# A recurrence with attention in a transformer kernel: three gate instructions with product, scale and sum in one, and another order of waits

## Chip, cores and metric

One Trainium2 chip, one core. The metric is the device time of one execution in microseconds, read as the median of the runs.

## Reference

The program is a stack of blocks on x of shape (2, 512, 128), each added to x: cross attention with slots, mixtures of experts, a recurrence, transformer layers, a ternary feed-forward. The change touches only the recurrence. With H = 128, S = 77 context rows `enc_hiddens`, and both batch rows:

```python
def step(h, x_t):
    hid = jnp.broadcast_to(h[:, None, :], (Bn, Sn, Hn))
    combined = jnp.concatenate([hid, enc_hiddens], axis=2)
    score = jnp.tanh(jnp.einsum('bsk,kh->bsh', combined, W_att))
    score = jnp.einsum('bsh,h->bs', score, V_att[:, 0])
    attn = jax.nn.softmax(score, axis=-1)
    context = jnp.einsum('bs,bsh->bh', attn, enc_hiddens)
    inp = jnp.concatenate([x_t, context], axis=1)
    gz, gr, gh = jnp.split(inp @ Wi + b, 3, axis=1)
    rz, rr, rh = jnp.split(h @ Uh, 3, axis=1)
    z = jax.nn.sigmoid(gz + rz)
    r = jax.nn.sigmoid(gr + rr)
    hh = jnp.tanh(gh + r * rh)
    h_new = z * h + (1.0 - z) * hh
    return (h_new, h_new)
```

It is scanned over 512 positions, each of which needs the state of the one before.

## The kernel before

The features (128) lie on the partitions. Ahead of the loop, `gru_stage` multiplies the context rows with the weights of the three gates into `encg` (128 x 3 x 2 x 77) and x with its gate weights into `gx`. What is left for a step is the attention, whose weights then mix the 77 columns of `encg` directly.

The loop runs over 512 positions t and in each over the two batch rows c = 0, 1, called lanes here. The two lanes are independent; they share the engines, and the order on each engine is written out by hand. A lane's step on the engines, in order:

- TensorE: `attend` (L926) adds the state's change `dh` into `att` in PSUM; `recur` (L934) adds to the gates r and z in PSUM; after the tanh, `scores` makes a rough score in bf16 (L943) and the exact one (L944); `recur_candidate` (L938) adds the candidate's part and signals `gates`.
- ScalarE: `tanh` (L962) of the 77 columns; `exp` (L967) with the sum as accumulator output; `candidate`, with the tanh of r and z (L972, `tzr`) and the candidate's tanh (L975, `cand`).
- VectorE: `top` (L1002), the negative maximum of the rough scores; `mix`, with the reciprocal of the sum (L1006), three weighings (L993: the product of 77 columns of `encg` and `e`, with the sum over them as accumulator output in `mac`), and two small instructions (L997), `zr` (two columns) and `in` (one), that multiply with 1/sum and add the PSUM column of the gates; `update` (L1021, `dh`).
- GpSimd: `omz` (L1044), 1 - z, and `h` (L1048), the new state into `hist`.

`exp` of one lane is written behind `candidate` of the other on ScalarE; `top` of one lane behind `mix` of the other, and `update` of the other behind that `top`, on VectorE:

```python
for t in range(T):
    tanh(0, t)
    if t:
        candidate(1, t - 1)
    exp(0, t)
    tanh(1, t)
    candidate(0, t)
    exp(1, t)
```

Each engine and lane has one semaphore. `Steps` names the points by their order on the engine: `st.sem(name, c)` counts one up, `st.at(name, c, t)` is the value at which `name` of step t is done. A VectorE instruction that reads the result of another one waits for it as for another engine.

Of the kernel before, what the change touches and what calls it, by code (L numbers as in the profile page):

```python
# [9 lines left out]
ALU = mybir.AluOpType  # L10
# [5 lines left out]
B, T, D, S = 2, 512, 128, 77  # L16
NT = B * T
P = 128
# [789 lines left out]
def gru_stage(k, w):  # L808

    nc, ps = k.nc, k.ps  # L810
    with ExitStack() as ctx:
        def sb(name, shape, dt=F32):
            return ctx.enter_context(nc.sbuf_tensor("g_" + name, shape, dt))
# [3 lines left out]
        encg = sb("encg", [P, 3, B, S])  # L817
# [6 lines left out]
        dh = [sb(f"dh{i}", [P, B]) for i in range(2)]  # L824
        th, e = sb("th", [P, B, S]), sb("e", [P, B, S])
        used = sb("used", [P, B, 3, S])
        ntop, esum, sinv = sb("ntop", [P, B]), sb("esum", [P, B]), sb("sinv", [P, B])
        mac = sb("mac", [P, B, 3])
        zr, tzr = sb("zr", [P, B, 2]), sb("tzr", [P, B, 2])
        hin, hh = sb("hin", [P, B]), sb("hh", [P, B])  # L830
        omz = sb("omz", [P, B])
        warm = sb("warm", [P, T], BF16)

        with ExitStack() as pctx:
# [4 lines left out]
            @block.tensor  # L839
            def _(pe):  # L840
                for c in range(B):
                    nc.tensor.matmul(ps[:, 4 * c, 0:S], w["att_e"], k.ctxT[:, c], start=True, stop=True).then_inc(*pre.sem("encp", c))
                for g in range(3):
                    for c in range(B):
                        if g:
                            pe.wait_ge(*pre.at(f"c{g - 1}_s", c))
                        nc.tensor.matmul(ps[:, 4 * c + 1, 0:S], w["wic"][:, g * D:(g + 1) * D], k.ctxT[:, c],
                                         start=True, stop=True).then_inc(*pre.sem(f"c{g}", c))
                for g in range(3):
                    for c in range(B):  # L850
                        if g >= 2:
                            pe.wait_ge(*ev.at(("ax" if c else "gx") + str(g - 2)))
                        nc.tensor.matmul(ps[:, 4 * c + 2 + g % 2], w["wix"][:, g * D:(g + 1) * D], k.xn[:, c],
                                         start=True, stop=True).then_inc(*pre.sem(f"g{g}", c))
                pe.wait_ge(*pre.at("encp_s", 0))
                pe.wait_ge(*ev.at("identb"))
                for i in range(12):
                    nc.tensor.matmul(ps[:, 0], identb[:], warm[:], start=True, stop=True)
# [24 lines left out]
            def _(dve):  # L883
# [8 lines left out]
                for g in range(3):  # L892
# [4 lines left out]
        SPAN = P  # L897
# [5 lines left out]
        gates = [ps[:, 4 * c + 2, 0:3 * SPAN].rearrange("p (g n) -> p g n", n=SPAN) for c in range(B)]  # L903
        plain = [ps[:, 4 * c + 2, 3 * SPAN:3 * SPAN + 1] for c in range(B)]

        st = Steps(k, "g", 2, pe="att rough score gates", act="tanh exp tzr cand",
                   dve="top sinv r z zr hm in dh", pool="omz h")
        summed = k.semaphore("g_summed")
        with nc.Block() as block:
            @block.tensor  # L910
# [45 lines left out]
            @block.scalar  # L956
            def _(act):
                A = nc.scalar.activation

                def tanh(c, t):  # L960
                    act.wait_ge(*st.at("att", c, t))
                    A(th[:, c], att[c], ACT.Tanh).then_inc(*st.sem("tanh", c))  # L962

                def exp(c, t):
                    act.wait_ge(*st.at("score", c, t))
                    act.wait_ge(*st.at("top", c, t))
                    A(e[:, c], score[c], ACT.Exp, bias=ntop[:, c:c + 1], accum_out=esum[:, c:c + 1])\  # L967
                        .then_inc(*st.sem("exp", c))

                def candidate(c, t):  # L970
                    act.wait_ge(*st.at("zr", c, t))
                    A(tzr[:, c], zr[:, c], ACT.Tanh, scale=0.5).then_inc(*st.sem("tzr", c))  # L972
                    act.wait_ge(*st.at("in", c, t))
                    act.wait_ge(*st.at("tzr", c, t))
                    A(hh[:, c:c + 1], plain[c], ACT.Tanh, bias=hin[:, c:c + 1], scale=tzr[:, c, 1:2])\  # L975
                        .then_inc(*st.sem("cand", c))

# [8 lines that stand above are left out]
                candidate(1, T - 1)  # L986

            @block.vector
            def _(dve):
                V = nc.vector  # L990

                def weigh(name, g, c):
                    V.scalar_tensor_tensor(out=used[:, c, g], in0=encg[:, g, c], scalar=1.0, in1=e[:, c], op0=ALU.mult, op1=ALU.mult,  # L993
                                           accum_out=mac[:, c, g:g + 1]).then_inc(*st.sem(name, c))

                def fma(name, c, out, a, scalar, b):
                    V.scalar_tensor_tensor(out=out, in0=a, scalar=scalar, in1=b, op0=ALU.mult, op1=ALU.add)\  # L997
                        .then_inc(*st.sem(name, c))

                def top(c, t):  # L1000
                    dve.wait_ge(*st.at("rough", c, t))
                    V.tensor_reduce(ntop[:, c:c + 1], rough[c], AX, ALU.max, negate=True).then_inc(*st.sem("top", c))  # L1002

                def mix(c, t):
                    dve.wait_ge(*st.at("exp", c, t))
                    V.reciprocal(sinv[:, c:c + 1], esum[:, c:c + 1]).then_inc(*st.sem("sinv", c))  # L1006
                    weigh("r", 1, c)
                    weigh("z", 0, c)
                    dve.wait_ge(*st.at("gates", c, t))
                    dve.wait_ge(*st.at("z", c, t))  # L1010
                    fma("zr", c, zr[:, c], mac[:, c, 0:2], sinv[:, c:c + 1], gates[c][:, 0:2, t % SPAN])
                    weigh("hm", 2, c)
                    dve.wait_ge(*st.at("hm", c, t))
                    fma("in", c, hin[:, c:c + 1], mac[:, c, 2:3], sinv[:, c:c + 1], gates[c][:, 2, t % SPAN:t % SPAN + 1])

                def update(c, t):
                    if t:
                        dve.wait_ge(*st.at("h", c, t - 1))
                    dve.wait_ge(*st.at("omz", c, t))
                    dve.wait_ge(*st.at("cand", c, t))  # L1020
                    V.scalar_tensor_tensor(out=dh[1 - t % 2][:, c:c + 1], in0=hh[:, c:c + 1], scalar=hist[:, c, t:t + 1],  # L1021
                                           in1=omz[:, c:c + 1], op0=ALU.subtract, op1=ALU.mult).then_inc(*st.sem("dh", c))

                for t in range(T):
                    if t:
                        mix(1, t - 1)
                    top(0, t)
                    if t:
                        update(1, t - 1)
                    mix(0, t)  # L1030
                    top(1, t)
                    update(0, t)
                mix(1, T - 1)
                update(1, T - 1)
                for c in range(B):
                    dve.wait_ge(*st.at("h", c, T - 1))
                    V.tensor_tensor(k.x[:, c], k.x[:, c], hist[:, c, 1:T + 1], ALU.add).then_inc(summed, 1)
                dve.wait_ge(summed, B)
# [1410 lines left out]
def layer2_stage(k, w):  # L2449
    norm_stage(k, "n2")  # L2450
    gru_stage(k, w)
# [173 lines left out]
```

## Time and profile before

| | us |
|---|---|
| median of 3 runs | 4559.13 (4556.88 to 4564.08) |
| the profiled execution | 4555.23 |
| its span, first to last instruction | 4553.4 |
| busy: TensorE, VectorE, ScalarE, GpSimd | 3742.8, 2845.1, 2234.7, 707.3 |
| mean granted TensorE clock, as a share of full speed | 0.931 |

The span holds eight stages one after another; the recurrence is the third. A share of busy time over the whole span says little on one of them, so the rows further down are from inside the recurrence. How to read them: a row of the timeline gives the start in us from the span's start, the time taken, engine, line, operation, the tile written and the tiles read, the count, and, in brackets, how long the engine sat idle before it and who ended that. A row of grouped instructions gives the count, the busy time and the mean of one in ns, then the idle time of the engine just before all of them. "PEld" is TensorE's loading of weights, "ACT" ScalarE, "DVE" VectorE. "DVEq" and "ACTq" are the engines' queues, where a wait that doesn't ride on an instruction is an instruction by itself. An instruction with an accumulator output shows as two rows, the second one a read of the accumulator.

### The profile page before, as it was taken

What the parts mean: (1) busy time and instruction counts of PE and PEld (TensorE: products, weight loads), DVE (VectorE), ACT (ScalarE), POOL (GpSimd) and SP (SyncE); (2) the same over time, 40 slices, a digit from 0 to 9 for tenths busy, and PEclk for the clock granted to TensorE, in tenths of its full rate; (3) what the DMA queues carried; (4) which work ended last, traced back from release to release, by engine and by line L of the source; (5) the groups of instructions that cost most, each with busy time, mean ns of one, the idle gap of its engine ahead of it and who ended that gap; (6) DMA issues with size and microseconds to landing.
All of it is one profiled execution on the core that took longest, in us unless ns stands there. A gap on an engine that the chain in (4) does not pass through costs nothing. (4 is left out here: it accounts for less than half of the span.)

```text
span 4553.4 us, 70928 instructions
## 1 busy us (share of the span) xinstructions
PE 3742.8 (82%) x20207; PEld 2115.2 (46%) x20268; DVE 2845.1 (62%) x13500; ACT 2234.7 (49%) x6560; POOL 707.3 (16%) x2308
## 2 busy tenths in 40 slices
PE   7877777777777777777799999678888888888868
PEld 2366666666666666666533234322333333333222
DVE  3467777777777777777654554546666666666534
ACT  5345555555555555555533334214555555555423
POOL 0312222222222222222230000300000001000002
PEclk8999999999999999999999999768888888888879
DMA  0100000000000000000101000011111111111000
GB/s 9 56 1 2 1 1 1 1 2 1 1 1 1 1 2 1 1 1 1 36 1 37 1 1 1 22 56 45 45 58 45 57 58 45 58 53 51 31 30 5
DMA packets 48789, 93.75 MB, mean 21 GB/s; under 512 B 11296, under 2 KB 31792, under 8 KB 48144
## 3 DMA queue, kind: packets, MB, share of 16 engines
q1 hardware_dynamic: 48400, 89.22, 6.1%
q8 instruction: 164, 2.69, 0.2%
q14 instruction: 225, 1.84, 0.1%
HBM read 72.88 MB, written 15.39 MB: 19 GB/s over the span
## 5 line engine op out<-in xcount | busy, mean ns | idle before, releaser
L926 PE MATMUL ps<-g_dh,w_p 128*128 128x77 f32 x2032 | 454.1, 305 | 445.0 <-DVE g_dh L1021 444.7
L2257 ACT ACTIVATE t_ex<-ps 128x1024 f32<-128x1024 f32 (+1 forms) x480 | 471.8, 1021 | 571.2 <-PE ps L2204 557.6
L934 PE MATMUL ps<-g_dh,w_p 128*128 128x128 f32 x4064 | 668.2, 286 | 0.0
L993 DVE SCALAR_TENSOR_TENSOR g_used<-g_encg,g_e 128x77 f32<-128x77 f32 x3072 | 626.4, 229 | 1.9 <-issue 1.4
L926 PEld LDWEIGHTS ps<-g_dh,w_p 128*128 128x128 f32 x2032 | 303.9, 189 | 638.3 <-DVE g_dh L1021 637.6
L2352 DVE TENSOR_REDUCE t_ncol<-ps 128x1 f32<-128x512 f32 x768 | 486.2, 682 | 154.0 <-PE ps L2177 153.4
L934 PEld LDWEIGHTS ps<-g_dh,w_p 128*128 128x128 f32 x4064 | 540.1, 193 | 0.0
L962 ACT ACTIVATE g_th<-ps 128x77 f32<-128x77 f32 x1024 | 241.5, 236 | 606.7 <-PE ps L926 606.7
L1021 DVE SCALAR_TENSOR_TENSOR g_dh<-g_hh,g_hist,g_omz 128x1 f32<-128x1 f32 x1024 | 224.3, 219 | 386.1 <-ACT g_hh L975 385.7
L975 ACT ACTIVATE g_hh<-ps,g_hin,g_tzr 128x1 f32<-128x1 f32 x1024 | 359.9, 351 | 213.7 <-DVE g_hin L997 213.4
L938 PE MATMUL ps<-g_dh,g_uhh 128*128 128x129 f32 x2032 | 439.0, 298 | 0.0
L944 PE MATMUL ps<-g_th,g_vrep 128*128 128x77 f32 x2048 | 437.1, 295 | 0.0
L2177 PE MATMUL ps<-t_kst,t_qst 96*128 96x512 bf16 x768 | 304.2, 461 | 79.3 <-DVE t_ncol L2352 59.1
L1048 POOL TENSOR_TENSOR g_hist<-g_hist,g_dh 128x1 f32<-128x1 f32 x1024 | 244.8, 239 | 751.5 <-DVE g_dh L1021 751.5
L967 ACT ACTIVATE g_e<-ps,g_ntop 128x77 f32<-128x77 f32 x1024 | 325.0, 317 | 12.0 <-DVE g_ntop L1002 7.4
L1044 POOL TENSOR_SCALAR g_omz<-g_tzr 128x1 f32<-128x1 f32 x1024 | 194.8, 190 | 828.5 <-ACT g_tzr L972 828.5
L944 PEld LDWEIGHTS ps<-g_th,g_vrep 128*128 128x128 f32 x2048 | 321.6, 197 | 0.8
L938 PEld LDWEIGHTS ps<-g_dh,g_uhh 128*128 128x128 f32 x2032 | 310.1, 193 | 0.0
L997 DVE SCALAR_TENSOR_TENSOR g_zr<-g_mac,g_sinv,ps 128x2 f32<-128x2 f32 x1024 | 222.1, 217 | 120.6 <-DVE g_used L993 3.8
L993 DVE DVE_READ_ACCUMULATOR g_used<-g_encg,g_e 128x1 f32 x3072 | 251.8, 82 | 0.5
L1002 DVE TENSOR_REDUCE g_ntop<-ps 128x1 f32<-128x77 f32 x1024 | 236.9, 231 | 15.4 <-PE ps L943 15.3
L997 DVE SCALAR_TENSOR_TENSOR g_hin<-g_mac,g_sinv,ps 128x1 f32<-128x1 f32 x1024 | 220.3, 215 | 37.0
(486 smaller groups left out, 5731.3 us busy)
## 6 DMA issues: line engine op xcount, KB each, us to landing
t_qst<-t_turn_q SPq DMA_DIRECT2D x288, 96.0 KB
t_kst<-t_turn_k SPq DMA_DIRECT2D x144, 96.0 KB
t_turn_q<-t_part SPq DMA_DIRECT2D x24, 384.0 KB, 2.5
t_turn_k<-t_part SPq DMA_DIRECT2D x12, 384.0 KB, 3.3
t_wf<-in_t_wf SPq DMA_DIRECT2D x6, 514.5 KB, 5.5
m_experts<-in_experts SPq DMA_DIRECT2D x1, 3072.0 KB, 12.9
t_wa<-in_t_wa SPq DMA_DIRECT2D x6, 448.0 KB, 3.6
t_wx<-in_t_wx SPq DMA_DIRECT2D x6, 448.0 KB, 4.3
```

What stands on the lines that cost most here:

```text
L926: M(att[c], w["att_h"], moved(c, t, S), start=False, stop=True, skip_group_check=True).then_inc(*st.sem("att", c))
L934: return M(gates[c][:, g], w["uh"][:, g * D:(g + 1) * D], moved(c, t, SPAN), start=False, stop=False, skip_group_check=True)
L938: M(ps[:, 4 * c + 2, 2 * SPAN:3 * SPAN + 1], uhh[:], moved(c, t, SPAN + 1), start=False, stop=True, skip_group_check=True).then_inc(*st.se ...
L944: M(score[c], vrep[:], th[:, c], start=True, stop=True, skip_group_check=True).then_inc(*st.sem("score", c))
L967: A(e[:, c], score[c], ACT.Exp, bias=ntop[:, c:c + 1], accum_out=esum[:, c:c + 1])\
L975: A(hh[:, c:c + 1], plain[c], ACT.Tanh, bias=hin[:, c:c + 1], scale=tzr[:, c, 1:2])\
L993: V.scalar_tensor_tensor(out=used[:, c, g], in0=encg[:, g, c], scalar=1.0, in1=e[:, c], op0=ALU.mult, op1=ALU.mult, accum_out=mac[:, c, g: ...
L997: V.scalar_tensor_tensor(out=out, in0=a, scalar=scalar, in1=b, op0=ALU.mult, op1=ALU.add)\
L1048: nc.gpsimd.tensor_tensor(hist[:, c, t + 1:t + 2], hist[:, c, t:t + 1], dh[1 - t % 2][:, c:c + 1], ALU.add)\
L2177: M(ps[:, at], qst[0:SHIFT_ROW, c, h, t * P:(t + 1) * P], kst[0:SHIFT_ROW, c, h], start=True, stop=True)\
L2257: A(ex[0:kw, slot[pf, c, l, n]], ps[0:kw, at:at + 2], ACT.Exp, scale=SCALE).then_inc(*st.sem(f"{pf}e{n}", c))
L2352: V.tensor_reduce(ncol[:, c, n % TT, n // TT:n // TT + 1], ps[:, at], AX, ALU.max, negate=True)\
```

## The change

Three edits, all in `gru_stage`. The three weighings and the two small instructions become three instructions, `gate`, in the order r, z, in. Each forms the product of 77 columns, multiplies it with 1/sum (`scale`, a pointer to one value per partition in SBUF), and sums over the columns starting from the PSUM column of its gate (`scalar`, a pointer into PSUM). So they wait for the reciprocal and for `gates` before the first of them, and `mac` is gone. The tanh of r and z waits for `z`. And the waits of `exp`, `candidate` and `update` are written in another order, with the wait for the previous `h` left out in `update`.

```diff
         st = Steps(k, "g", 2, pe="att rough score gates", act="tanh exp tzr cand",
-                   dve="top sinv r z zr hm in dh", pool="omz h")
+                   dve="top sinv r z in dh", pool="omz h")
...
                 def exp(c, t):
+                    act.wait_ge(*st.at("top", c, t))
                     act.wait_ge(*st.at("score", c, t))
-                    act.wait_ge(*st.at("top", c, t))
...
                 def candidate(c, t):
-                    act.wait_ge(*st.at("zr", c, t))
+                    act.wait_ge(*st.at("z", c, t))
                     A(tzr[:, c], zr[:, c], ACT.Tanh, scale=0.5).then_inc(*st.sem("tzr", c))
+                    act.wait_ge(*st.at("tzr", c, t))
                     act.wait_ge(*st.at("in", c, t))
-                    act.wait_ge(*st.at("tzr", c, t))
...
-                def weigh(name, g, c):
-                    V.scalar_tensor_tensor(out=used[:, c, g], in0=encg[:, g, c], scalar=1.0, in1=e[:, c], op0=ALU.mult, op1=ALU.mult,
-                                           accum_out=mac[:, c, g:g + 1]).then_inc(*st.sem(name, c))
-
-                def fma(name, c, out, a, scalar, b):
-                    V.scalar_tensor_tensor(out=out, in0=a, scalar=scalar, in1=b, op0=ALU.mult, op1=ALU.add)\
-                        .then_inc(*st.sem(name, c))
+                def gate(name, g, c, t, out):
+                    V.tensor_tensor_reduce(out=used[:, c, g], in0=encg[:, g, c], in1=e[:, c], scale=sinv[:, c:c + 1],
+                                           scalar=gates[c][:, g, t % SPAN:t % SPAN + 1], op0=ALU.mult, op1=ALU.add,
+                                           accum_out=out).then_inc(*st.sem(name, c))
...
                     V.reciprocal(sinv[:, c:c + 1], esum[:, c:c + 1]).then_inc(*st.sem("sinv", c))
-                    weigh("r", 1, c)
-                    weigh("z", 0, c)
+                    dve.wait_ge(*st.at("sinv", c, t))
                     dve.wait_ge(*st.at("gates", c, t))
-                    dve.wait_ge(*st.at("z", c, t))
-                    fma("zr", c, zr[:, c], mac[:, c, 0:2], sinv[:, c:c + 1], gates[c][:, 0:2, t % SPAN])
-                    weigh("hm", 2, c)
-                    dve.wait_ge(*st.at("hm", c, t))
-                    fma("in", c, hin[:, c:c + 1], mac[:, c, 2:3], sinv[:, c:c + 1], gates[c][:, 2, t % SPAN:t % SPAN + 1])
+                    gate("r", 1, c, t, zr[:, c, 1:2])
+                    gate("z", 0, c, t, zr[:, c, 0:1])
+                    gate("in", 2, c, t, hin[:, c:c + 1])

                 def update(c, t):
-                    if t:
-                        dve.wait_ge(*st.at("h", c, t - 1))
+                    dve.wait_ge(*st.at("cand", c, t))
                     dve.wait_ge(*st.at("omz", c, t))
-                    dve.wait_ge(*st.at("cand", c, t))
```

## Rows read from the trace of the kernel before

**Rows 1.** Waits that are instructions: count, ns min/median/max, first and last start

```profile
L1010 DVEq EVENT_SEMAPHORE  x1024: 21/21/21, 256.3 to 2258.8; - x171
...
L974 ACTq EVENT_SEMAPHORE  x1024: 17/17/17, 256.8 to 2259.3; - x171
```

**Rows 2.** Timeline of ScalarE, a little over one turn: start us, us, instruction

```profile
1211.54 0.35 ACT L975 ACTIVATE g_hh<-ps,g_hin,g_tzr 128x1 f32<-128x1 f32 x1 [0.20 <-DVE g_hin L997]
1211.79 0.32 ACT L967 ACTIVATE g_e<-ps,g_ntop 128x77 f32<-128x77 f32 x1
1212.00 0.20 ACT L967 ACTIVATION_READ_ACCUMULATOR g_e<-ps,g_ntop 128x1 f32 x1
1212.79 0.24 ACT L962 ACTIVATE g_th<-ps 128x77 f32<-128x77 f32 x1 [0.59 <-PE ps L926]
1213.06 0.20 ACT L972 ACTIVATE g_tzr<-g_zr 128x2 f32<-128x2 f32 x1
1213.47 0.35 ACT L975 ACTIVATE g_hh<-ps,g_hin,g_tzr 128x1 f32<-128x1 f32 x1 [0.20 <-DVE g_hin L997]
1213.72 0.32 ACT L967 ACTIVATE g_e<-ps,g_ntop 128x77 f32<-128x77 f32 x1
```

**Rows 3.** Timeline of VectorE in the same turn

```profile
1212.03 0.22 DVE L1021 SCALAR_TENSOR_TENSOR g_dh<-g_hh,g_hist,g_omz 128x1 f32<-128x1 f32 x1 [0.38 <-ACT g_hh L975]
1212.23 0.16 DVE L1006 RECIPROCAL g_sinv<-g_esum 128x1 f32<-128x1 f32 x1
1212.31 0.22 DVE L993 SCALAR_TENSOR_TENSOR g_used<-g_encg,g_e 128x77 f32<-128x77 f32 x1
...
1212.46 0.23 DVE L993 SCALAR_TENSOR_TENSOR g_used<-g_encg,g_e 128x77 f32<-128x77 f32 x1
1212.62 0.08 DVE L993 DVE_READ_ACCUMULATOR g_used<-g_encg,g_e 128x1 f32 x1
1212.81 0.22 DVE L997 SCALAR_TENSOR_TENSOR g_zr<-g_mac,g_sinv,ps 128x2 f32<-128x2 f32 x1
1212.94 0.23 DVE L993 SCALAR_TENSOR_TENSOR g_used<-g_encg,g_e 128x77 f32<-128x77 f32 x1
1213.10 0.08 DVE L993 DVE_READ_ACCUMULATOR g_used<-g_encg,g_e 128x1 f32 x1
1213.22 0.21 DVE L997 SCALAR_TENSOR_TENSOR g_hin<-g_mac,g_sinv,ps 128x1 f32<-128x1 f32 x1
1213.35 0.23 DVE L1002 TENSOR_REDUCE g_ntop<-ps 128x1 f32<-128x77 f32 x1
```

**Rows 4.** Timeline of TensorE, matmuls and weight loads, in the same turn

```profile
1211.46 0.43 PE L938 MATMUL ps<-g_dh,g_uhh 128*128 128x129 f32 x2
...
1213.08 0.21 PE L943 MATMUL ps<-g_th,g_vrepb 128*128 128x77 bf16 x1
...
1212.31 0.30 PEld L926 LDWEIGHTS ps<-g_dh,w_p 128*128 128x128 f32 x2 [0.61 <-DVE g_dh L1021]
```

**Rows 5.** Groups of VectorE in 0 to 130 us: count | busy, mean ns

```profile
L499 DVE TENSOR_SCALAR s_slots<-s_n,w_p,s_bu 128x512 f32<-128x512 f32 x4 | 2.0, 539 | 0.0
...
L494 DVE TENSOR_SCALAR x_res<-x_res,w_p 128x512 f32<-128x512 f32 x2 | 0.9, 478 | 0.0
...
L437 DVE TENSOR_SCALAR s_kT<-ps,w_p 128x77 f32<-128x77 f32 x2 | 0.5, 299 | 1.0 <-PE ps L342 1.0
...
L444 DVE COPY s_kraw<-ps 128x77 f32<-128x77 f32 x2 | 0.5, 234 | 0.4 <-PE ps L348 0.4
```

**Rows 6.** Two instructions with two pointer scalars, back to back: timeline, then their group

```profile
16.78 0.54 DVE L434 TENSOR_SCALAR s_cn<-s_cn,w_p 128x77 f32<-128x77 f32 x2
...
L434 DVE TENSOR_SCALAR s_cn<-s_cn,w_p 128x77 f32<-128x77 f32 x2 | 0.5, 310 | 0.0
```

**Rows 7.** The page's costliest groups: count | busy us, mean ns | idle before, us

```profile
L997 DVE SCALAR_TENSOR_TENSOR g_zr<-g_mac,g_sinv,ps 128x2 f32<-128x2 f32 x1024 | 222.1, 217 | 120.6 <-DVE g_used L993 3.8
...
L997 DVE SCALAR_TENSOR_TENSOR g_hin<-g_mac,g_sinv,ps 128x1 f32<-128x1 f32 x1024 | 220.3, 215 | 37.0
```

More of the change, by code:

```diff
@@ L827, in gru_stage @@
         ntop, esum, sinv = sb("ntop", [P, B]), sb("esum", [P, B]), sb("sinv", [P, B])
-        mac = sb("mac", [P, B, 3])
         zr, tzr = sb("zr", [P, B, 2]), sb("tzr", [P, B, 2])
```

## The prediction

> **What bounds the kernel now.** I first looked for the stretch of the program that the change touches. The recurrence makes 1024 turns: 512 positions, two batch rows in turn (lanes 0 and 1). The wait instruction ahead of the gate instruction `zr` runs 1024 times between 256.3 and 2258.8 us [rows 1], so a mean turn is 2002.5/1023 = 1.957 us, and 44% of the span lies here. The rest of the program is not edited.
>
> Then the timeline of one turn on ScalarE [rows 2] and VectorE [rows 3]. No engine is full: a turn is a chain across engines. Follow it from one `exp` start to the next. `exp` starts at 1211.79, and its accumulator read starts at 1212.00 and takes 0.20, to 1212.20. On VectorE the reciprocal starts at 1212.23, the first weighing (r) at 1212.31, the second (z) at 1212.46, z's accumulator read ends at 1212.70, `zr` starts at 1212.81, the third weighing at 1212.94 with its read ending at 1213.18, and `in` starts at 1213.22, ending at 1213.43. `cand` starts on ScalarE at 1213.47, and the other lane's `exp` at 1213.72, right behind it: it starts while the 0.35 of `cand` still runs, so I read it as waiting for room on ScalarE (its last semaphore, that of `top`, came 0.14 earlier). That gives 0.41 + 0.03 + 1.24 (reciprocal to `cand`) + 0.25 = 1.93 us, the ordinary turn. The mean is 0.03 longer, since not every turn is an ordinary one; I leave that as it is.
>
> There is a second loop, that of one lane, over two turns: `cand` 1211.54, `dh` 1212.03, `tanh` 1212.79, the rough scores on TensorE 1213.08 to 1213.29 [rows 4], `top` 1213.35 to 1213.58, `exp` 1213.72. It is tight within about 0.06: `top` starts 0.13 behind `in` on the same engine, whether or not the rough scores have come, and `exp` starts 0.14 after `top` ends. So both loops have to be recomputed for the changed kernel. TensorE is not a third bound: its weight loads sit idle for 0.61 of a turn, waiting for `dh` [rows 4].
>
> **The change part by part.** Before, the path from the reciprocal to `cand` held three weighings with their reads and two small sums. Afterwards it holds the reciprocal, a wait for it, and three fused instructions.
>
> *Price of one fused instruction.* It has the streams of a weighing (two tensors of 77 elements from SBUF, one accumulator output) and two pointer scalars more: 1/sum in SBUF, and the gate column in PSUM. The trace of before has no such instruction, so I put it together. The weighing has a start-to-start distance of 0.145 (1212.31 to 1212.46) and is 0.24 from its start to the end of its read (1212.94 to 1213.18). A pointer scalar: a 77-column instruction takes 234 ns without one and 299 with one, and a 512-column one takes 478 with one and 539 with two [rows 5], so 61 to 65 ns each, and two of them add up. In the distance to the next start it counts nearly as much: `zr`, with one pointer, is followed after 0.13, the reciprocal, with none, after 0.08 [rows 3]. Two instructions with two pointers took 0.54 together where one takes 0.310, so the second starts 0.23 after the first [rows 6]. I take 0.060 per pointer in both. Distance of fused instructions: 0.145 + 0.120 = 0.265. Start to result: 0.24 + 0.12 = 0.36. Bounds: if both pointers load at once, 0.205 and 0.30; if the pointer in PSUM costs twice one in SBUF, 0.325 and 0.42. No row shows a pointer scalar in PSUM. That PSUM as a tensor input costs no more (`zr`, with one, 217 ns [rows 7]; `dh`, without, 0.22 [rows 3]) makes me take the middle.
>
> *The wait for 1/sum.* The r weighing starts 0.08 after the reciprocal, before that is done. The new one needs its result: the reciprocal's 0.163 (0.16 in [rows 3]) + 0.036, the idle time before `in` (37.0 us in 1024 times [rows 7]), a wait of VectorE for itself. So 0.20. Behind it are queued the three gates and the next `top`. The wait for `gates` costs nothing: that pass of TensorE runs from 1211.46 to 1211.89 [rows 4], over before the reciprocal starts.
>
> *Waits in another order.* There are two prices of a wait: 120.6/1024 = 0.118 before `zr`, which has a wait instruction of its own ahead of it (21 ns), and 0.036 before `in`, which has none [rows 1, 7]. The wait that is written first rides on the instruction, and a second one gets the extra instruction: it has the line of the second, L1010 and L974 [rows 1]. So the order says which event is answered quickly, and the difference is 0.082 on VectorE. For ScalarE, whose wait instruction takes 17 ns instead of 21 [rows 1], I scale it: 0.066. In `candidate`, the late event (`in`) moves from the quick place to the slow one: 0.035 becomes 0.10. Bounds 0.035 and 0.12. In `update`, `cand` moves to the quick place: `dh` starts 0.14 after `cand` ends now (1211.89 to 1212.03), then 0.04. In `exp` `top` moves to the quick place: 0.14 becomes 0.04. Both help only the lane's loop. The wait of `update` for the previous `h` goes: POOL makes `omz` after it, in order, so it cost nothing.
>
> *The new turn.* The reciprocal to `cand`: 0.20 + 2 x 0.265 + 0.36 + 0.10 = 1.19, against 1.24 (1.239 summed from unrounded parts): 0.049 less. `cand`'s other event, `tzr`, can now start after z: 0.20 + 0.265 + 0.36 + 0.035 + 0.204 + 0.035 = 1.10 behind the reciprocal, before 1.19, so it is hidden by 0.09. The turn: 0.41 + 0.03 + 1.19 + 0.25 = 1.88.
>
> *What is late next.* The lane's loop from `cand` to its own next `exp`: 0.35 + 0.04 to `dh`, 0.76 to `tanh`, 0.50 to the end of the rough scores, 0.04, `top` 0.23, 0.04 = 1.96, where 0.25 + 1.88 = 2.13 is left. `top` behind `in` on VectorE: 0.44 + 0.20 + 3 x 0.265 = 1.44 after `exp`, done and seen at 1.71, before 1.88. Both hold with 0.17 to spare, so the whole 0.049 arrives: 0.049 x 1024 = 50 us. The profiled execution took 4555.23 (span 4553.4), 3.9 below the median of 4559.13. 4555.2 - 50 = 4505, as a median 4509; I say 4508.
>
> *A rule against this change.* The weighing has two fp32 streams from SBUF and takes 0.23 from start to end, a 77-column copy with one stream 0.234 [rows 3, 5]: a second stream costs nothing. The Trainium skill ("Vector Engine (DVE) Microarchitecture Reference", Points that are easy to get wrong) says that an instruction of the weighing's form with two non-bf16 SBUF sources runs at half throughput. By the rows it does not here. Were it so for the fused instruction alone, that would be rival A with some 0.07 on each.
>
> **The rivals.**
> A, slower: the fused instruction is dearer than its parts, by a fixed amount or by the PSUM pointer. Three such costs stand in series, so each ns more on each costs 3 x 1024 ns = 3.1 us. The gain is gone at 16 ns per instruction. With 60 ns, a second pointer's worth: 3 x 0.060 - 0.049 = +0.131, x 1024 = +134, 4693 as a median. For it: the form appears nowhere in this trace, and its second pointer is of an unseen kind. Against it: streams, accumulator and pointers all have rows, and they add.
> B, slower: no overlap between fused instructions. Rows show a start 0.08 before the end of the one in front [rows 6]. Without that, the distance is 0.36 instead of 0.265: +0.19 - 0.049 = +0.141, +145, 4704. The Trainium skill ("VectorE: DVE Perf Modes", The DRAIN you can't avoid) says that the next operation doesn't start until the pipe is empty; the same section lets an instruction that isn't held start earlier, which is what the rows show.
> C, much faster: the two pointers, one in SBUF and one in PSUM, load at once. 0.20 + 0.41 + 0.30 + 0.10 = 1.01, 0.229 less per turn; the lane's loop then binds at about the same turn (1.96 - 0.25 = 1.71). -230, 4329. For it: different memories. Against it: two in SBUF add fully.
> D, the extra wait on ScalarE costs nothing more than the direct one: 0.065 less, 4442. Against it: the two prices of a wait [rows 7].
>
> **How the numbers follow.** Forecast, gain of 0.01 to 0.085 per turn, 4470 to 4549: 0.55, likeliest 4508. D 0.06. C 0.08. A 0.26, of which 0.07 falls within 0.2% of 4559 (9 us, about what a measurement of this kernel can tell from no change), and 0.20 in all lies below 4640. B 0.05. Faster 0.55 + 0.06 + 0.08 = 0.69, same 0.07, slower 0.24. The range from 4440 to 4640 holds the forecast, D and most of A, 0.81. The likeliest case's own range is 4470 to 4549.
>
> **What would show it.** In the profile after: starts of the three fused rows 0.265 apart (the sum's main term; 0.205 speaks for C, 0.33 and more for A or B); 0.20 between reciprocal and r; 0.36 from the third's start to the end of its read; 0.10 from there to `cand`; still 0.25 from `cand` to `exp`, which says that this loop still binds; `dh` 0.04 after `cand`. Wrong would be the whole frame if `exp` came later than 0.25 after `cand`: then the lane's loop or `top` binds and the sum is to be made there.

## The result and the profile after

The changed kernel took 4542.64 us, the median of 5 runs (4539.38 to 4548.78), against 4557.59 (4556.67 to 4564.08) for the kernel before, taken again beside it: a ratio of 0.9967, 95% interval 0.9952 to 0.9981. It is faster, by 15 us (0.3%) where 50 were forecast. The time lies in the stated range and in the likeliest case's own, but the gain is less than a third of the forecast.

First the stage. GpSimd's `omz` runs once in a turn, and its first and last start give the mean turn. The rows of the kernel before and of the changed one, from the view of one line (count, ns min/median/max, first and last start us):

```profile
L1044 POOL TENSOR_SCALAR g_omz<-g_tzr x1024: 190/190/192, 256.9 to 2259.4; 128x1 f32<-128x1 f32 x171
```

```profile
L1035 POOL TENSOR_SCALAR g_omz<-g_tzr x1024: 190/190/192, 254.7 to 2239.5; 128x1 f32<-128x1 f32 x171
```

1023 turns took 2002.5 before and 1984.8 after, 17.7 us less, or 0.017 per turn where 0.049 was forecast. The rest of the two profiled executions differs by a few us, as it does between any two (span outside these turns: 2550.9 and 2556.1).

The timeline of VectorE in a turn of the changed kernel, which answers to [rows 3] (start us, us, instruction):

```profile
1212.41 0.22 DVE L1012 SCALAR_TENSOR_TENSOR g_dh<-g_hh,g_hist,g_omz 128x1 f32<-128x1 f32 x1 [0.33 <-ACT g_hh L974]
1212.72 0.16 DVE L1002 RECIPROCAL g_sinv<-g_esum 128x1 f32<-128x1 f32 x1
1212.92 0.36 DVE L992 CUSTOM_DVE_ANT_0 g_used<-g_encg,g_e,ps 128x77 f32<-128x77 f32 x1
...
1213.21 0.36 DVE L992 CUSTOM_DVE_ANT_0 g_used<-g_encg,g_e,ps 128x77 f32<-128x77 f32 x1
1213.49 0.08 DVE L992 DVE_READ_ACCUMULATOR2_ANT g_zr<- 128x1 f32 x1
1213.49 0.36 DVE L992 CUSTOM_DVE_ANT_0 g_used<-g_encg,g_e,ps 128x77 f32<-128x77 f32 x1
1213.77 0.08 DVE L992 DVE_READ_ACCUMULATOR2_ANT g_hin<- 128x1 f32 x1
1213.77 0.23 DVE L998 TENSOR_REDUCE g_ntop<-ps 128x1 f32<-128x77 f32 x1
```

And ScalarE in the same turn, which answers to [rows 2]:

```profile
1212.03 0.35 ACT L974 ACTIVATE g_hh<-ps,g_hin,g_tzr 128x1 f32<-128x1 f32 x1
1212.28 0.32 ACT L966 ACTIVATE g_e<-ps,g_ntop 128x77 f32<-128x77 f32 x1
...
1213.17 0.24 ACT L961 ACTIVATE g_th<-ps 128x77 f32<-128x77 f32 x1 [0.48 <-PE ps L925]
1213.61 0.20 ACT L971 ACTIVATE g_tzr<-g_zr 128x2 f32<-128x2 f32 x1 [0.20 <-DVE g_zr L992]
1213.95 0.35 ACT L974 ACTIVATE g_hh<-ps,g_hin,g_tzr 128x1 f32<-128x1 f32 x1
1214.20 0.32 ACT L966 ACTIVATE g_e<-ps,g_ntop 128x77 f32<-128x77 f32 x1
```

Read it against the forecast. The reciprocal to r: 0.20, as forecast. r to z 0.29 and z to `in` 0.28, where 0.265 was forecast. From the start of `in` to the end of its read, 1213.85: 0.36, as forecast. From there to `cand`: 0.10, as forecast. `cand` to `exp`: 0.25, as before, so the same loop binds. `dh` starts 0.03 after `cand` ends (1212.38 to 1212.41), where it was 0.14. From the reciprocal to `cand` that makes 1.23, against 1.24 before and 1.19 forecast. Over all starts in the trace, in ns: the median distance r to z is 289 and z to `in` 284; reciprocal to `cand` 1234 against 1239; the median turn 1924 against 1929. So the ordinary turn gained 5 ns, and the two distances took 43 of the 49 that the sum had.

The group of the three, from the page:

```profile
L992 DVE CUSTOM_DVE_ANT_0 g_used<-g_encg,g_e,ps 128x77 f32<-128x77 f32 x3072 | 954.3, 360 | 39.4 <-DVE g_sinv L1002 2.5
```

VectorE is busy for 2916.7 us where it was 2845.1, with 2048 rows less. From the reciprocal's start to `top`'s start it works 1.02 us in a turn where it worked 0.97, because the first of the three waits for the end of the reciprocal, and the first weighing started 0.083 before that end.

### The profile page after: what moved, and what is told of

It reads as the page before. It is cut to its first block and busy times, and to the rows that moved or that the text cites. A ratio compares the mean times of both kernels' runs of the same rounds, so it can differ in the third digit from the quotient of the medians.

```text
span 4540.9 us, 68941 instructions
## 1 busy us (share of the span) xinstructions
PE 3739.8 (82%) x20268; PEld 2106.1 (46%) x20268; DVE 2916.7 (64%) x11452; ACT 2236.1 (49%) x6560; POOL 656.4 (14%) x2308
## 5 line engine op out<-in xcount | busy, mean ns | idle before, releaser
L992 DVE CUSTOM_DVE_ANT_0 g_used<-g_encg,g_e,ps 128x77 f32<-128x77 f32 x3072 | 954.3, 360 | 39.4 <-DVE g_sinv L1002 2.5
L971 ACT ACTIVATE g_tzr<-g_zr 128x2 f32<-128x2 f32 x1024 | 208.2, 203 | 211.5 <-DVE g_zr L992 211.3
L1039 POOL TENSOR_TENSOR g_hist<-g_hist,g_dh 128x1 f32<-128x1 f32 x1024 | 194.5, 190 | 575.8 <-DVE g_dh L1012 575.8
L1002 DVE RECIPROCAL g_sinv<-g_esum 128x1 f32<-128x1 f32 x1024 | 167.3, 163 | 92.6 <-ACT g_e L966 6.9
L2195 PE MATMUL ps<-t_qst,t_kst 128*128 128x512 bf16 x768 | 218.8, 384 | 6.9 <-DMA t_qst<-t_nrow 3.9
```

The lines of the kernel that those rows point to most:

```text
L992: V.tensor_tensor_reduce(out=used[:, c, g], in0=encg[:, g, c], in1=e[:, c], scale=sinv[:, c:c + 1], scalar=gates[c][:, g, t % SPAN:t % SPA ...
```

## The experiments

They asked three things: what makes up the 0.285 between fused instructions; what the order of the waits is worth; and where the 12.6 us come from that the turns gained beyond 1023 x 5 ns. All times of a distance or a turn without a row beside them are medians over all starts in the trace.

**One wait of the changed kernel put back.**

```diff
                 def candidate(c, t):
...
-                    act.wait_ge(*st.at("tzr", c, t))
                     act.wait_ge(*st.at("in", c, t))
+                    act.wait_ge(*st.at("tzr", c, t))
```

> The changed kernel with one edit undone: in candidate the wait for in is written first again. Theory (the second wait written costs an instruction of its own, and in is the late event): from the end of in's accumulator read to cand 0.10 becomes some 0.05 (0.035 for the wait itself, but the other event, tzr, ends 0.24 after z's read and needs its own wait instruction, so cand comes about 0.33 after z's read instead of 0.38). The turn 1.925 becomes 1.875, 51 us less than the changed kernel: about 4491. Rival (the order in which waits are written changes nothing on ScalarE): 4543 as the changed kernel.

Measured: 4489.28 (4487.6 to 4496.76), ratio to the kernel before 0.9848 (0.983 to 0.9867). Its timeline, `in`'s read (VectorE), `tzr` and `cand` (ScalarE):

```profile
1211.27 0.08 DVE L992 DVE_READ_ACCUMULATOR2_ANT g_hin<- 128x1 f32 x1
...
1211.10 0.20 ACT L971 ACTIVATE g_tzr<-g_zr 128x2 f32<-128x2 f32 x1 [0.20 <-DVE g_zr L992]
1211.39 0.35 ACT L974 ACTIVATE g_hh<-ps,g_hin,g_tzr 128x1 f32<-128x1 f32 x1
```

1211.35 to 1211.39: 0.047 instead of 0.096, and the median turn 1876 ns instead of 1924. It isn't the 0.035 of the quick place (the wait that rides on the instruction): `tzr`, now in the slow one (the wait that is an instruction by itself), ends 0.094 before `cand` (1211.30 to 1211.39), and the price of the slow place is 0.096. The changed kernel gave away 53 us here, more than three times what it gained as a whole. And it shows what the fused instructions are worth when this wait is left alone: 71 us against the kernel before (the order in `exp` and `update`, which this kernel keeps, buys nothing in the next run).

**The new order of waits alone**, on the kernel before, without fused instructions:

```diff
                 def exp(c, t):
+                    act.wait_ge(*st.at("top", c, t))
                     act.wait_ge(*st.at("score", c, t))
-                    act.wait_ge(*st.at("top", c, t))
...
+                    act.wait_ge(*st.at("tzr", c, t))
                     act.wait_ge(*st.at("in", c, t))
-                    act.wait_ge(*st.at("tzr", c, t))
...
                 def update(c, t):
-                    if t:
-                        dve.wait_ge(*st.at("h", c, t - 1))
+                    dve.wait_ge(*st.at("cand", c, t))
                     dve.wait_ge(*st.at("omz", c, t))
-                    dve.wait_ge(*st.at("cand", c, t))
```

> The kernel before with the new order of the waits in exp, candidate and update, and no fused instruction. Theory: in to cand rises from 0.035 to 0.10 on the loop that binds, cand to dh falls from 0.14 to 0.04 and top to exp is free to, on the loop that doesn't. The turn 1.929 becomes 1.99, about +62 us: 4620. Rival 1 (the lane's loop binds, so the shorter way to dh pays): below 4557, down to 4450. Rival 2 (order has no price): 4558.

Measured: 4614.5 (4611.57 to 4616.57), ratio 1.0117 (1.0102 to 1.0132). `in` and `cand` in its timeline:

```profile
1212.16 0.21 DVE L997 SCALAR_TENSOR_TENSOR g_hin<-g_mac,g_sinv,ps 128x1 f32<-128x1 f32 x1
...
1212.47 0.35 ACT L975 ACTIVATE g_hh<-ps,g_hin,g_tzr 128x1 f32<-128x1 f32 x1 [0.26 <-DVE g_hin L997]
```

1212.37 to 1212.47, 0.10 where it was 0.04, and a median turn of 1990 ns: +61, of which 60 are that one wait. `dh` started 0.03 after `cand` here too, and it bought nothing: the lane's loop did not bind.

**The same on VectorE**, one swap in the kernel before:

```diff
-                    dve.wait_ge(*st.at("gates", c, t))
                     dve.wait_ge(*st.at("z", c, t))
+                    dve.wait_ge(*st.at("gates", c, t))
                     fma("zr", c, zr[:, c], mac[:, c, 0:2], sinv[:, c:c + 1], gates[c][:, 0:2, t % SPAN])
```

> The kernel before with one swap: ahead of zr the wait for z is written before that for gates, so that z, the late event, rides on the instruction. Theory: 0.118 before zr becomes 0.036, the turn 0.08 shorter, 84 us: 4474. Rival (the order has no price on VectorE): 4558.

Measured: 4481.92 (4478.57 to 4487.71), ratio 0.9833 (0.9817 to 0.9849). The end of z's read and `zr`:

```profile
1212.06 0.09 DVE L993 DVE_READ_ACCUMULATOR g_used<-g_encg,g_e 128x1 f32 x1
1212.18 0.22 DVE L997 SCALAR_TENSOR_TENSOR g_zr<-g_mac,g_sinv,ps 128x2 f32<-128x2 f32 x1
```

1212.15 to 1212.18, 0.03 where it was 0.118. Exchanging two lines gained 76 us, five times the whole change, and as much as the three fused instructions with the better order (71). It is less than the 84 expected, and not all of it is this wait: the reciprocal to `cand` fell by 0.077, but the median turn only by some 0.06, or 61 us (`exp` and its read took 0.01 more), and the rest is fewer long turns, of which more below.

**What a fused instruction is made of.** Four kernels with one or both pointers exchanged, one run each. They leave 1/sum, the gate's PSUM column or both out of the result, so only their times are of use. In the changed kernel's `gate` each of them replaces one or both of these arguments:

```diff
-                    scale=sinv[:, c:c + 1]
+                    scale=1.0
...
-                    scalar=gates[c][:, g, t % SPAN:t % SPAN + 1]
+                    scalar=0.0
```

Both replacements make "no pointer", the second alone "scale pointer", the first alone "PSUM pointer"; "two SBUF pointers" keeps the scale and has `scalar=w["bi"][:, g:g + 1]`.

> The changed kernel with constants for both pointers: neither 1/sum nor the PSUM columns of the gates enter the result. What is left is a weighing done by the fused instruction. Distance: theory A (fixed extra) 0.165, its time 0.24; theory B (only the PSUM pointer is dearer) 0.145 and 0.229, as the weighing of the kernel before.

> The changed kernel with a constant 0 in place of the pointer into PSUM: the gates' PSUM columns are left out of the result; 1/sum stays a pointer into SBUF. Distance from one fused instruction to the next, 0.285 in the changed kernel. Theory A (a fused instruction has a fixed extra of 0.02, pointers cost 0.06): 0.225, its time 0.30. Theory B (the pointer into PSUM costs 0.08 instead of 0.06): 0.205, 0.29. Theory C (both pointers load at once and the first costs all): unchanged, 0.285.

> The changed kernel with a constant 1 in place of 1/sum: the softmax is left unnormalised; the pointer into PSUM stays. Distance between fused instructions: theory A (fixed extra, all pointers alike) 0.225; theory B (PSUM pointer 0.08) 0.225 as well, told apart by the run with the SBUF pointer alone; theory C (the first pointer costs all) 0.285.

> The changed kernel with the bias column in SBUF in place of the gate's column in PSUM, so the gates' PSUM columns are left out of the result; two pointers, both into SBUF. Distance: theory A (fixed extra) 0.285 and the turn as in the changed kernel, 4543; theory B (PSUM pointer dearer) 0.265, the turn 1.885, about 4500.

The r and z instructions in each one's timeline. No pointer:

```profile
1210.16 0.24 DVE L992 CUSTOM_DVE_ANT_0 g_used<-g_encg,g_e 128x77 f32<-128x77 f32 x1
...
1210.32 0.24 DVE L992 CUSTOM_DVE_ANT_0 g_used<-g_encg,g_e 128x77 f32<-128x77 f32 x1
```

The pointer to 1/sum in SBUF alone:

```profile
1211.12 0.30 DVE L992 CUSTOM_DVE_ANT_0 g_used<-g_encg,g_e,g_sinv 128x77 f32<-128x77 f32 x1
...
1211.35 0.30 DVE L992 CUSTOM_DVE_ANT_0 g_used<-g_encg,g_e,g_sinv 128x77 f32<-128x77 f32 x1
```

The pointer into PSUM alone:

```profile
1210.36 0.30 DVE L992 CUSTOM_DVE_ANT_0 g_used<-g_encg,g_e,ps 128x77 f32<-128x77 f32 x1
...
1210.59 0.30 DVE L992 CUSTOM_DVE_ANT_0 g_used<-g_encg,g_e,ps 128x77 f32<-128x77 f32 x1
```

Two pointers, both into SBUF:

```profile
1210.85 0.36 DVE L992 CUSTOM_DVE_ANT_0 g_used<-g_encg,g_e,w_p 128x77 f32<-128x77 f32 x1
...
1211.13 0.35 DVE L992 CUSTOM_DVE_ANT_0 g_used<-g_encg,g_e,w_p 128x77 f32<-128x77 f32 x1
```

Medians over all starts of each trace, in ns. The second line is from the kernel further down that has three weighings in a row; there the third weighing stands in the place of `in`.

| | r to z | z to `in` | start to end of read | the run, us |
|---|---|---|---|---|
| weighing, kernel before | 145 | | 241 | 4555.23 |
| weighing, three in a row | 145 | 159 | 241 | 4351.68 |
| fused, no pointer | 165 | 159 | 241 | 4262.54 |
| pointer in SBUF | 224 | 220 | 303 | 4358.98 |
| pointer in PSUM | 229 | 225 | 308 | 4370.99 |
| two in SBUF | 283 | 280 | 363 | 4525.31 |
| SBUF and PSUM, changed kernel | 289 | 284 | 365 | 4542.64 |

Each pointer adds about 60 to the distances and to the time to the result, as the rows of other instructions had said, and the two add up; one into PSUM costs 5 more. So 0.165 + 0.060 + 0.065 = 0.290 and 0.159 + 0.125 = 0.284, where 0.289 and 0.284 were measured.

What the sum lacked is the difference between its 0.145 and the 165 and 159 of the third line. The 0.145 is the distance behind the weighing r, which starts 0.083 before the reciprocal ends. The next distance between weighings is 159, and the fused instruction without pointers has 159 there too. In this place, then, it holds the next one off no longer than a weighing does; what was short was the 0.145. In the first place it is 20 longer than a weighing (165 against 145), but it starts behind the reciprocal's end. No run has a weighing that waits for the reciprocal, so how much of the 20 is the fused instruction's own stays open. Its result is no later (241).

Theory A's numbers hold within 5 ns, though its "fixed extra" of the fused instruction is shown for the first distance at most. B holds as a small part (5 ns a distance; the median turn is 1912 with two pointers in SBUF and 1924 in the changed kernel), and C, that both pointers load at once, falls.

**No fused instruction, the small ones moved.** What counts is the way from the reciprocal to `cand`. In the kernel before, `zr` waits for z with nothing beside it, and the third weighing comes only behind `zr`:

```diff
                     weigh("r", 1, c)
                     weigh("z", 0, c)
+                    weigh("hm", 2, c)
+                    dve.wait_ge(*st.at("z", c, t))
                     dve.wait_ge(*st.at("gates", c, t))
-                    dve.wait_ge(*st.at("z", c, t))
                     fma("zr", c, zr[:, c], mac[:, c, 0:2], sinv[:, c:c + 1], gates[c][:, 0:2, t % SPAN])
-                    weigh("hm", 2, c)
                     dve.wait_ge(*st.at("hm", c, t))
```

with `hm zr` for `zr hm` in the list of steps, and the waits of `exp`, `candidate` and `update` as in the changed kernel.

> No fused instruction. The kernel before with the three weighings one behind the other, then zr (waiting for z first, gates second) and in, and the waits of exp, candidate and update as in the changed kernel. Theory (the time from the reciprocal to cand is what counts, until the lane's loop binds at about 1.94 - 0.25 = 1.69 to 1.70): weighings at 0.08, 0.225, 0.37 behind the reciprocal, zr at 0.515, in at 0.65, tzr at 0.77, cand at 1.01 instead of 1.24. The turn 1.70, 0.23 less: about 4325. Rival (the fused form or the waits, not the place of the small instructions, carry the gain): near 4559, or 4620 with the price of the waits.

Measured: 4349.42 (4343.73 to 4353.64), ratio 0.9538 (0.9519 to 0.9557): 208 us faster than the kernel before, 193 faster than the changed one. Several edits are in it: z's wait first was worth 76 us by itself in the kernel before, and what the order in `update` is worth here comes with the next run. Its timeline on VectorE, ScalarE and TensorE (the rough and the exact scores):

```profile
1210.58 0.16 DVE L1006 RECIPROCAL g_sinv<-g_esum 128x1 f32<-128x1 f32 x1
1210.66 0.22 DVE L993 SCALAR_TENSOR_TENSOR g_used<-g_encg,g_e 128x77 f32<-128x77 f32 x1
...
1210.81 0.23 DVE L993 SCALAR_TENSOR_TENSOR g_used<-g_encg,g_e 128x77 f32<-128x77 f32 x1
...
1210.96 0.23 DVE L993 SCALAR_TENSOR_TENSOR g_used<-g_encg,g_e 128x77 f32<-128x77 f32 x1
...
1211.12 0.21 DVE L997 SCALAR_TENSOR_TENSOR g_zr<-g_mac,g_sinv,ps 128x2 f32<-128x2 f32 x1
1211.25 0.21 DVE L997 SCALAR_TENSOR_TENSOR g_hin<-g_mac,g_sinv,ps 128x1 f32<-128x1 f32 x1
1211.54 0.24 DVE L1002 TENSOR_REDUCE g_ntop<-ps 128x1 f32<-128x77 f32 x1
...
1211.37 0.20 ACT L972 ACTIVATE g_tzr<-g_zr 128x2 f32<-128x2 f32 x1
1211.60 0.35 ACT L975 ACTIVATE g_hh<-ps,g_hin,g_tzr 128x1 f32<-128x1 f32 x1
1211.85 0.32 ACT L967 ACTIVATE g_e<-ps,g_ntop 128x77 f32<-128x77 f32 x1
...
1211.29 0.21 PE L943 MATMUL ps<-g_th,g_vrepb 128*128 128x77 bf16 x1
1211.33 0.42 PE L944 MATMUL ps<-g_th,g_vrep 128*128 128x77 f32 x2
```

The third weighing fills the time until z's read is done, and `in` starts 0.13 behind `zr` with no idle time between them. Now `tzr` is the late event of `cand` (it ends 0.034 before it, `in` 0.145), so the changed kernel's order of waits, with `tzr` in the quick place, is right here. The reciprocal to `cand`: 1.02, forecast 1.01.

The turn is 1.737 by its median and not 1.70. `top` starts 0.29 behind `in`: it waits for the rough scores, which end at 1211.50. `exp` starts 0.07 after `top` ends and 0.10 after the exact scores end (1211.75), which is what the slow place on ScalarE costs: the new order in `exp` put them there. No run changes that order alone. So the lane's loop now binds as well as the turn. From `cand` to its own next `exp` the expectation put it at 1.94; it measures 1.99 here (0.35 + 0.03 + 0.76 + 0.54 + 0.23 + 0.08). With 1.47 from `exp` to `cand` that is 3.46 for two turns, or 1.73 each.

**The same kernel with `update`'s waits in their old order.**

```diff
                 def update(c, t):
+                    if t:
+                        dve.wait_ge(*st.at("h", c, t - 1))
+                    dve.wait_ge(*st.at("omz", c, t))
                     dve.wait_ge(*st.at("cand", c, t))
-                    dve.wait_ge(*st.at("omz", c, t))
```

> The kernel with the three weighings first and then zr and in (4349), with the waits of update in their old order. Theory: in that kernel the lane's loop binds, together with the turn, so the 0.10 that dh then starts later is paid once in two turns: 0.045 per turn, +46 us, 4395. Rival (the order of update's waits is hidden there too): 4349.

Measured: 4399.05 (4396.55 to 4405.22), 50 us more. `cand` ends at 1212.02, and `dh` starts 0.14 later:

```profile
1211.67 0.35 ACT L975 ACTIVATE g_hh<-ps,g_hin,g_tzr 128x1 f32<-128x1 f32 x1
...
1212.16 0.22 DVE L1021 SCALAR_TENSOR_TENSOR g_dh<-g_hh,g_hist,g_omz 128x1 f32<-128x1 f32 x1 [0.28 <-ACT g_hh L975]
```

So the new order in `update` is worth 50 us where the lane's loop binds. In the kernel before, where the other loop did, the whole new order of waits cost 55 (4614.5 against 4559.92 beside it).

**Where the long turns went.** In the first trace of the kernel before the 1023 turns took 29.2 us more than 1023 times their median, in the changed kernel's 16.5. That is the other 12.6 us of the stage. A second trace of both kernels, and the changed kernel with two small instructions more:

```diff
                                            in1=omz[:, c:c + 1], op0=ALU.subtract, op1=ALU.mult).then_inc(*st.sem("dh", c))
+                    for i in range(2):
+                        V.memset(pad[:, c, i:i + 1], 0.0).then_inc(*st.sem(f"pad{i}", c))
```

> The kernel before once more, for a second trace. The 1024 turns took 29 us more than 1024 ordinary ones in the first trace, and 17 us more in the changed kernel. Theory (part of the gain lies in fewer long turns, since the changed kernel has two VectorE instructions less per turn): again 27 to 31. Rival (long turns vary from run to run): 15 to 25.

> The changed kernel once more, for a second trace. The theory of fewer long turns: again 15 to 19 us above 1024 ordinary turns; the rival (they vary from run to run): anything from 12 to 30.

> The changed kernel with two small instructions more on VectorE in each turn, memsets of one column of a tile that nobody reads, behind dh, where the engine waits for the next exp anyway. Theory (the long turns come with the number of VectorE instructions): the ordinary turn stays at 1.924 and the sum of the long ones goes from 17 back to 29 us, 4555. Rival (it doesn't depend on the number): 4543 as the changed kernel.

Measured: 4556.34 and 4537.33 for the second runs, 4545.05 (4540.11 to 4551.17) for the padded kernel, ratio 0.9961 (0.9947 to 0.9976). `omz` in the second trace of the kernel before, and of the changed one:

```profile
L1044 POOL TENSOR_SCALAR g_omz<-g_tzr x1024: 192/192/194, 255.2 to 2257.5; 128x1 f32<-128x1 f32 x171
```

```profile
L1035 POOL TENSOR_SCALAR g_omz<-g_tzr x1024: 192/192/193, 256.0 to 2240.5; 128x1 f32<-128x1 f32 x171
```

2002.3 and 1984.5, within 0.3 of the first traces, so the 17.7 are no accident. The sum of the long turns was 24.8 (with a median turn 4 ns longer) and 15.2, and 17.0 with the padding. Counted from reciprocal to reciprocal, the changed kernel has 63 and 63 turns over 30 ns above their median, the kernel before 115 and 107. With the padding there are 65: they do not come with the number of VectorE instructions, and that theory fell. Nor do they need the fused instructions. The kernels that only changed waits had 75 and 79, the one with three weighings in a row 56 (12.4 us).

The traces show one thing more: most long turns stand at fixed places that come back every 128 turns, in both traces of a kernel alike. The kernel before has 12 such places in each 128 turns, worth 16.8 and 16.7 us in its two traces, the changed one 7, worth 8.5 and 8.5. So some 8 of the 12.6 us are a lasting property of the two programs. What happens at these places, and so why a kernel has more or fewer of them, stays open.

## Why the prediction was right or wrong

- **Where the time goes**: right. Two loops with almost the same length, of which the turn (`exp`, reciprocal, gates, `cand`, `exp`) binds. The 0.25 from `cand` to `exp` is there in both kernels, with waits in either order, `top` ending 0.14 or 0.20 before `exp` and the exact scores 0.175 or 0.28, which bears out that it is room on ScalarE.
- **The price of a pointer scalar, 0.060 each**: right, to 60 in SBUF and 65 in PSUM. Taking the middle for the unseen PSUM pointer was right.
- **The distance between fused instructions, 0.145 + 0.120 = 0.265**: this is the term that failed. It measured 0.289 and 0.284, together 43 ns of a difference of 49. The 0.120 for two pointers was 0.125. The 0.145 came from the two weighings right behind the reciprocal; without pointers the fused instruction measured 0.165 and 0.159, and the second distance of three weighings is 0.159 as well. [Rows 3] had a hint: z's accumulator read starts 0.16 behind z, not 0.145. Rival A (dearer than its parts) named the effect, with its condition: gone at 16 ns on each of three. The extra fell on two of them, the third's result was only 5 late, and the wait on ScalarE gave 4 back: 24 + 19 + 5 - 4 = 44, so 5 ns stayed. A forecast near no change was the fair reading of a point of decision only 16 ns away.
- **The wait for 1/sum, 0.20, and the start to result, 0.36**: right (0.20, 0.365).
- **The slow place for `in` on ScalarE, 0.10**: right (0.096), and scaled from VectorE's wait by the two wait instructions' times. Rival D fell. That the change carries this cost was in the sum; that it takes back 53 of the 71 us that the fused instructions gain without it, and could be taken out by itself, was not said.
- **`tzr` hidden by 0.09**: right. It ends 0.142 before `cand`; less the 0.035 of its own wait that is 0.107.
- **`update` and `exp` gain nothing, since only the lane's loop has them**: right (the run with waits alone). That the new order in `exp` puts the exact scores into the slow place was not said; it costs nothing here, where they end 0.28 before `exp`, and they are 0.10 before it in the kernel with three weighings in a row.
- **Long turns "left as they are"**: wrong, by 12.6 us in the change's favour. It is most of what was measured: the ordinary turn, which is all that the sum speaks of, gained 5 us where 50 were forecast. That the whole came to 15 is luck as far as the prediction goes.
- The sum made again: 5 x 1.024 us from the ordinary turn, 12.6 from long ones, 17.7 for the stage; the medians differ by 15.
- **The rule on two fp32 streams** (the Trainium skill, "Vector Engine (DVE) Microarchitecture Reference", Points that are easy to get wrong): the weighing took 0.23, no more than a copy with one stream, as the prediction said. The fused instruction, which is another one and so outside the rule, took 0.24 with no pointer: no such cost there either.
- **The rule that the next instruction waits for an empty pipe** (the Trainium skill, "VectorE: DVE Perf Modes", The DRAIN you can't avoid): starts lie 0.075 before the end of the one in front (0.285 of 0.36), so the exception in that section holds for this kind as well, and rival B fell.

## What to carry to other kernels

In a chain of small instructions that wait for each other, look first at which of several waits comes last and whether it rides on the instruction: the order of waits was worth 50 to 76 us in each of four pairs of kernels here, each time more than the whole change, and one swap of two lines in the kernel before (76) brought as much as the fused instructions with their best order (71). Before instructions are fused to save their fixed costs, count what the fused one carries (60 ns for each pointer scalar, on it and on all behind it), take a distance from a pair that stands as the new one will stand, and try to put independent work between a producer and its consumer instead: three weighings in a row, then the two small ones, gained 208 us together with the new order of waits, and 161 without the new order in `update`. A gain that is the small difference of two large sums needs a chance for "no change", however sure each term looks.

## What the runs showed of the hardware

- A wait that has its own instruction costs 0.082 us more on VectorE (0.118 against 0.036) and 0.061 more on ScalarE (0.096 against 0.035) when its event is the late one, and nothing when its event is well ahead: in the kernel before `tzr` has the slow place and ends 0.204 before `cand`, which starts 0.035 behind `in`. In the run with one wait put back it ends 0.094 before, and `cand` starts 0.047 behind `in`, 0.012 more.
- A 77-column weighing holds the next one off for 145 ns when it is the first behind the reciprocal, and for 159 when it is the second in a row. The fused instruction without pointers holds it off for 165 and 159 in the same places, at the same time to its result, 241.
- GpSimd's one-column `h` takes 190 ns in the changed kernel and 239 in the kernel before. There it ran beside VectorE's weighings; now mostly beside the reciprocal. It takes 190 too in the kernel with the new waits alone, where it runs beside the reciprocal and the first half of a weighing. That it is the sharing of something with VectorE is argued only; it was on no path that counts.
